# Another order for the steps of layer 0, on every engine at once

## The chip, the cores and the metric

The kernel runs on one core of one Trainium2 chip. The metric is the device time of one execution in microseconds (us); the median of several executions counts. The core has five instruction streams, each of which takes its instructions strictly in order: PE (TensorE, matmuls), DVE (VectorE), ACT (ScalarE), POOL (GpSimd) and SP (SyncE, which issues most of the DMAs). They wait for each other through semaphores.

## The reference

Two layers follow each other on an input of 8 batches x 512 rows x 256 values. Each normalises its input rows and adds to them the output of a token mixer and of a feed-forward part.

```
x  = L0_attn_x                                   # (8, 512, 256)
xn = layernorm(x)
x  = x + attention0(xn) + experts0(xn)           # layer 0
xn = layernorm(x)
x  = x + state_space(xn) + routed_attention(xn)  # layer 1
return x

attention0: q, k, v = rmsnorm(xn @ Wq), rmsnorm(xn @ Wk), rmsnorm(xn @ Wv); g = xn @ Wg
            gt = log_sigmoid(xn @ Wgt) / 16      # a log-decay for each of 16 heads and row
            # in chunks of 64 rows: S_t = exp(g_t) S_{t-1} + k_t^T v_t;  o_t = q_t S_t
            return (silu(g) * rmsnorm(o)) @ Wo
experts0:   the 2 best of 8 experts for each row, weighted by their softmax score:
            y = (silu(xs @ w1) * (xs @ w3)) @ w2, summed over the two experts
```

The change touches layer 0 alone.

## The kernel before

**How the work is cut.** Layer 0 takes the 8 batches one after another, each in 4 tiles of 128 rows. Within a tile the attention works on two chunks of 64 rows. The experts work on groups of two batches (4 groups): the rows of a group are sorted by expert into a scratch tensor in HBM of 23 tiles of 128 rows, each tile goes through one expert, and the results are gathered back.

**Steps.** The work of layer 0 is 3040 steps, each with a kind, a batch or group, and an index. A step belongs to one engine. The kinds that matter here:

- Attention, in the order of the data: `xn1` (normalised input, DVE L1207), `xt` (its transpose, PE), `qk` and `vg` (projections, PE), `qc`, `kc`, `vgc` (evictions, ACT), `qt`, `kt`, `qst` (transposes, PE L774 and L781), `dc` (decay factors, a scan on DVE, L1360), `sc` (scores, PE), `at` (scores times decay, DVE L1370), `ou` (outer products, PE), `kv` and `st` (the running state, DVE L1383, L1396, L1399), `cx` (the state's share of the output, PE), `o` (the output, PE), `oe` (eviction, ACT L1052), `ob` (transpose, PE L845), `sq` (ACT), `hs` (DVE), `hr` (ACT L1083 and L1085), `oc` and `og` (DVE), `ogt` (transpose, PE L852), `ogc` (ACT L1066), `wo` (output projection, PE).
- Experts: `sx` and `sca` (scaled rows and their scatter into sorted order, POOL L672 and L682), `ld` (a sorted tile is loaded, SP), `tt` (its transpose, PE L885), `up` and `dn` (matmuls with the expert's weights `WX`), `si` (SiLU, ACT L1099), `hd` (DVE L1421), `ht` (PE L899), `hc` (ACT), `yc` (ACT L1113, the tile's result `YS`), `yst` (stored, SP).
- Joining: `gad`, 16 for a group, gathers the expert rows back and adds them to `X` (POOL L692, an indirect DMA; each needs all 23 `yst` of the group). Then `ya` adds the attention's output (DVE L1427, needs both `gad` of its tile), `rs` takes the statistics (DVE L1433 to L1435), `rp` the reciprocal deviation (POOL L699), `xn` normalises (DVE L1442), `s2` is a product for layer 1's routing (DVE L1450), and `x1s`, `xns`, `ss` store the results (SP).

**What sets the order.** Nothing is planned when the kernel is built. The table `L0_ORDER` (L87) holds a number from 0 to 3039 for each step. `ordered_plan` (L345) sorts the steps by it, and each engine walks through the one list and issues its own steps. The list also assigns the 8 PSUM banks: `Banks` (L291) hands the bank that was freed first in the list to the next step that needs one. Buffers in SBUF are fixed (for example `XL` has 6 slots, `YS` 4, `dec` 2).

**Tables of ScalarE.** Exponentials and logarithms (`ga`, `gx`, `er`, `src`, `rf`, `hr`) and SiLU (`sg`, `si`) need different function tables. The kernel issues a load of the first kind (L2976, through `load_ln_exp`) when an exponential step follows a SiLU step; before a SiLU that follows an exponential the compiler puts one. So the number of table loads hangs on the order of these steps.

**The end of layer 0.** The engines meet at a barrier, and layer 1 starts (PE L2333, ACT L2976, DVE L2778).

## Time and profile before

| | |
|---|---|
| median of 3 runs | 1793.97 us (1791.50 to 1795.19) |
| profiled execution: first to last instruction | 1782.7 us |
| what lies around that span, from the median | 11.3 us |
| layer 0 in it: first matmul to layer 1's first matmul | 13.9 to 569.7 us |
| PE, DVE, ACT, POOL busy over the whole span | 92%, 84%, 75%, 76% |

The profile gives the times of one execution. It holds no total time of that execution besides its span, so the rest of the time is read as the difference from the median. "Busy" is the time in which an engine executes something; the granted clock (PEclk) is the share of its full speed that TensorE was given. All stretches below are in us from the start of the span. Layer 1 is not touched, and all rows but the last of the timeline are of layer 0.

### The profile page before, as it was taken

Reading aid. Unit: us, or ns where it says so; the run is one execution under the profiler, and the core shown is the slowest. Engines: PE = TensorE matmul, PEld = TensorE weight load, DVE = VectorE, ACT = ScalarE, POOL = GpSimd, SP = SyncE. Lnnn points to the kernel's source line nnn. Section 1 sums busy time; section 2 is a strip of 40 time slices with the busy share of each in tenths; the row PEclk is TensorE's granted clock in tenths of the full one; section 3 lists DMA queues with packets and bytes.
Section 4 is the critical chain, followed back from the end, with each engine's and each line's share of the span. In section 5 each row is a group of like instructions: output and inputs, shape, how many; then the busy total and the mean of one; then the engine's idle time right before and its main releaser. Section 6 shows DMA issues by size and latency. Waiting matters only on the chain.

```text
span 1782.7 us, 44372 instructions
## 1 busy us (share of the span) xinstructions
PE 1631.9 (92%) x13580; PEld 1005.0 (56%) x13580; DVE 1494.5 (84%) x2798; ACT 1330.3 (75%) x3259; POOL 1353.8 (76%) x1114
## 2 busy tenths in 40 slices
PE   6999899899884888799999999999999999999988
PEld 4576585685673354355456456456556555544645
DVE  6848758668565999989989999999989999998997
ACT  4867666666652867968978987888897897797765
POOL 2807707618634078998999899899899999889996
PEclk9999999999996989999999999999999999999999
DMA  9446445645465843374373455446535446445430
GB/s 283 153 131 139 141 141 140 163 148 122 132 177 135 218 139 94 109 202 107 121 195 95 143 137 131 126 133 149 150 105 147 121 124 175 102 143 155 113 95 25
DMA packets 164993, 247.65 MB, mean 139 GB/s; under 512 B 30776, under 2 KB 109304, under 8 KB 164760
## 3 DMA queue, kind: packets, MB, share of 16 engines
q1 hardware_dynamic: 152472, 228.02, 45.9%
q0 software_dynamic: 12288, 16.79, 4.6%
q8 instruction: 114, 1.87, 0.5%
q14 instruction: 119, 0.97, 0.2%
HBM read 168.08 MB, written 73.50 MB: 136 GB/s over the span
## 4 chain that ended last, share of the span: by engine, by line
PE 31%; DVE 11%; issue 9%; ACT 8%; POOL 6%; DMA 2%; SPq 1%; DVEq 0%; POOLq 0%; ACTq 0%
PE bank L2323 28%; POOL HB L2274 3%; DVE bank L2846 3%; PE bank L2423 3%; DVE HB L2846 2%; POOL HB L2280 2%; DVE SU L2818 2%; ACT bank L2636 1%; ACT PR L2674 1%; DVE HB L2851 1%; ACT PT L2558 1%; DVE rows L2793 1%; DMA BC<-ssm_scratch 1%; ACT PR L2667 1%; PE bank L2451 1%
## 5 line engine op out<-in xcount | busy, mean ns | idle before, releaser
L2274 POOL TENSOR_TENSOR HB<-DD,BC 128x512 f32<-128x512 f32 x512 | 642.0, 1282 | 98.7 <-DMA DD<-SU 45.7
L2636 ACT ACTIVATE bank<-DD,A 128x512 f32<-128x512 f32 x512 | 349.6, 694 | 116.7 <-DVE HB L2851 74.2
L2280 POOL TENSOR_TENSOR HB<-HB,BC 128x512 f32<-128x512 f32 x256 | 324.9, 1285 | 31.2 <-DVE HB L2846 29.8
L2846 DVE TENSOR_TENSOR_SCAN bank<-bank,HB 128x512 f32<-128x512 f32 x256 | 310.7, 1214 | 23.5 <-ACT bank L2636 18.0
L2846 DVE TENSOR_TENSOR_SCAN HB<-bank,HB 128x512 f32<-128x512 f32 x256 | 309.8, 1210 | 7.8 <-ACT bank L2636 4.6
L2851 DVE TENSOR_TENSOR HB<-bank,BC 128x512 f32<-128x512 f32 x256 | 175.1, 684 | 15.9 <-DVE bank L2846 0.9
L692 POOL DMA_INDIRECT X<-expert_out_scratch,slot x64 | 111.1, 1736 | 66.2 <-DMA expert_out_scratch<-YS 39.4
L2323 PE MATMUL bank<-HB,fold 128*32 128x512 f32 x1024 | 137.0, 607 | 22.4 <-POOL HB L2280 10.9
L2423 PEld LDWEIGHTS bank<-ident,PR 128*128 128x128 f32 x768 | 86.7, 142 | 83.4 <-issue 44.9
L2423 PE MATMUL bank<-ident,PR 128*128 128x128 f32 x768 | 114.6, 281 | 18.8 <-ACT PR L2674 7.4
L2323 PE MATMUL bank<-XT,edge 128*128 128x512 f32 x256 | 122.7, 613 | 2.2 <-ACT XT L2558 2.0
L2323 PE MATMUL bank<-Wv,XRT 128*128 128x512 f32 x256 | 121.0, 608 | 0.8 <-ACT PT L2558 0.7
L2323 PE MATMUL bank<-Ka,Qa 64*128 64x128 f32 (+1 forms) x768 | 109.1, 404 | 13.5 <-ACT PT L2558 3.2
L2323 PE MATMUL bank<-XRT,Wk 128*128 128x512 f32 x256 | 120.0, 599 | 0.9 <-ACT PT L2558 0.8
L2558 ACT ACTIVATE PT<-bank 128x512 f32<-128x512 f32 x192 | 109.1, 598 | 10.8 <-PE bank L2423 8.0
L2323 PEld LDWEIGHTS bank<-PT,Va 128*64 128x64 f32 x1536 | 83.1, 137 | 38.8 <-issue 28.2
L2323 PE MATMUL bank<-PT,Va 128*64 128x128 f32 x1536 | 102.4, 279 | 2.0 <-ACT PT L2558 1.7
L717 PE MATMUL bank<-WX,XLT 128*128 x368 | 94.2, 393 | 7.5 <-issue 7.5
L2667 ACT ACTIVATE PR<-bank,nmax 128x128 f32<-128x128 f32 x256 | 90.9, 375 | 12.4 <-DVE nmax L2874 8.9
L2323 PE MATMUL bank<-Wao,OT 128*128 128x256 f32 x384 | 94.0, 388 | 0.8 <-DVE OT L2893 0.8
L682 POOL DMA_INDIRECT sorted_scratch<-XSC,slot x64 | 81.1, 1268 | 17.8 <-issue 14.9
L2674 ACT ACTIVATE PR<-bank,nmax 128x512 f32<-128x512 f32 x128 | 87.3, 688 | 5.8 <-DVE nmax L2877 3.7
(286 smaller groups left out, 3584.1 us busy)
## 6 DMA issues: line engine op xcount, KB each, us to landing
DD<-dd_scratch SPq DMA_DIRECT2D x488, 128.0 KB, 3.2
ROW<-row_scratch SPq DMA_DIRECT2D x64, 256.0 KB
BC<-ssm_scratch SPq DMA_DIRECT2D x128, 128.0 KB, 3.9
US<-us_scratch SPq DMA_DIRECT2D x32, 512.0 KB, 4.9
dd_scratch<-SU SPq DMA_DIRECT2D x16, 1024.0 KB, 5.5
us_scratch<-SU SPq DMA_DIRECT2D x15, 1024.0 KB, 6.5
XL<-sorted_scratch SPq DMA_DIRECT2D x92, 128.0 KB, 2.4
expert_out_scratch<-YS SPq DMA_DIRECT2D x92, 128.0 KB, 1.8
```

Of the source, the lines that this page charges most:

```text
L692: pool.indirect_dma_start(X[:, b % 2, t], None, scr["expert_out"][g % 2], bass.IndirectOffsetOnAxis(slot[:, g % 2, x, c:c + 1], 0), comput ...
L717: return pe.matmul(out, lhsT, rhs, start=start, stop=stop)
L2274: done(pool.tensor_tensor(HB[:, c % HR], du, bc, ALU.mult), "dbu")
L2280: done(pool.tensor_tensor(h, h, bc, ALU.mult), "cg")
L2323: return pe.matmul(out, lhsT, rhs, start=start, stop=stop)
L2423: q = pe.transpose(bank[:, j * P:(j + 1) * P], PR[:, m % 2, j * P:(j + 1) * P], ident[:])
L2558: done(act.activation(dst, banks.of[made, b, i][:], ACT.Copy), copy)
L2636: done(act.activation(PD[n % 2][:], delta, ACT.Exp, scale=A[:, k:k + 1]), "dA")
L2667: done(act.activation(PR[:, m % 2, cols], banks.of["score", b, m][:, cols], ACT.Exp, bias=nmax[:, m % 4, j:j + 1], accum_out=sums[:, m // ...
L2674: done(act.activation(PR[:, m % 2], banks.of["score", b, m][:], ACT.Exp, bias=nmax[:, m % 4, 0:1], accum_out=sums[:, a, h:h + 1]), "exp")
L2846: done(dve.tensor_tensor_scan(h if n % 2 else dA, dA, h, 0.0, ALU.mult, ALU.add), "scan")
L2851: done(dve.tensor_tensor(HB[:, (NCH * b + n) % HR], PD[n % 2][:], bc, ALU.mult), "mult")
```

## The change

The 3040 numbers of `L0_ORDER` are others. No step is added or taken away, no instruction of a step changes, and the buffers have the same sizes. Since the table is long, its first lines stand for it:

```diff
 L0_ORDER = {
-    "x_ld": [0, 22, 97, 270, 505, 988, 1329, 1719],
-    "bn": [2, 3, 4, 1, 24, 23, 25, 26, 102, 104, 103, 101, 298, 272, 271, 300, 580, 579, 581, 570, 1107, 989, 990,
...
+    "x_ld": [0, 20, 51, 193, 372, 667, 751, 1346],
+    "xx": [3, 1, 4, 2, 6, 7, 5, 8, 1145, 1090, 1467, 1473, 1504, 1490, 1501, 1521, 1831, 2187, 2184, 2061, 2210,
...
```

What this does to the engines is seen in their instruction lists. `x16` and the like count instructions; `WX,HT` is the second matmul of an expert tile (`dn`), `QT,KT` is `sc`, `v,K` is `ou`, `Q2T,S` is `cx`, `AT,v` is `o`, `Wo,OGT` is `wo`, `ident,OT` is `ob`, `ident,O` is `ogt`, `ident,Q` is `qst`, `Wvg,XT` is `vg`.

PE, from the last expert tile of layer 0 on, before (27 rows follow it in layer 0; the first of them):

```order
L717 MATMUL bank<-WX,HT 128x256
L717 MATMUL bank<-QT,KT 64x128 x16
L717 MATMUL bank<-v,K 32x32 x24
L717 MATMUL bank<-Q2T,S 32x64 x16
L717 MATMUL bank<-v,K 32x32 x32
L717 MATMUL bank<-AT,v 32x64 x32
L717 MATMUL bank<-Q2T,S 32x64 x16
L852 MATMUL bank<-ident,O 128x128 x4
L717 MATMUL bank<-QT,KT 64x128 x16
```

The same place now (79 rows follow it in layer 0):

```order
L717 MATMUL bank<-WX,HT 128x256
L781 MATMUL bank<-ident,Q 128x128 x2
L717 MATMUL bank<-Wo,OGT 128x256 x2
L781 MATMUL bank<-ident,Q 128x128 x6
L852 MATMUL bank<-ident,O 128x128 x2
L717 MATMUL bank<-v,K 32x32 x16
L717 MATMUL bank<-Wvg,XT 128x512 x2
L717 MATMUL bank<-Wo,OGT 128x256 x2
L717 MATMUL bank<-Q2T,S 32x64 x16
L717 MATMUL bank<-v,K 32x32 x16
L717 MATMUL bank<-Wvg,XT 128x512 x2
```

Before, the heads of batch 7 and the output projections of batches 6 and 7 stood behind the last expert tile. Now all projections of batch 7 and most of the attention of batch 6 stand there too.

POOL, the end of layer 0, before. `L692` is `gad`, `L699` is `rp` (four of them for a batch), `L488` the end of layer 0:

```order
L692 DMA X<-expert_out_scratch,slot 128x256 x5
L699 TENSOR_TENSOR rstd<-ve,half 128x1 x7
L692 DMA X<-expert_out_scratch,slot 128x256 x15
L699 TENSOR_TENSOR rstd<-ve,half 128x1 x4
L692 DMA X<-expert_out_scratch,slot 128x256
L699 TENSOR_TENSOR rstd<-ve,half 128x1 x4
L488 UNCONDITIONAL_BRANCH
```

And now:

```order
L692 DMA X<-expert_out_scratch,slot 128x256 x6
L699 TENSOR_TENSOR rstd<-ve,half 128x1
L692 DMA X<-expert_out_scratch,slot 128x256 x3
L699 TENSOR_TENSOR rstd<-ve,half 128x1
L692 DMA X<-expert_out_scratch,slot 128x256 x3
L699 TENSOR_TENSOR rstd<-ve,half 128x1
L692 DMA X<-expert_out_scratch,slot 128x256
L699 TENSOR_TENSOR rstd<-ve,half 128x1 x7
L488 UNCONDITIONAL_BRANCH
```

Before, one gather of batch 7 stood behind four `rp` of batch 6. Now the last gather has all but one `rp` of batch 6 behind it.

ACT, a stretch in which `hr` and `sg` alternate (`L1083` and `L1085` are `hr`, `L1046` with `SG` is `sg`, `L1092` is the eviction of a transposed expert tile), as it is now:

```order
L1046 ACT_TABLE_LOAD
L1046 ACTIVATE SG<-VG 128x256
L1061 ACTIVATE SQ<-bank,fq 128x256
L2976 ACT_TABLE_LOAD
L1076 ACTIVATE lr<-ssq,eps 128x12
L1077 ACTIVATE rfac<-lr 128x12
L1083 ACTIVATE lh<-hs,eps 128x16
L1085 ACTIVATE hr<-lh,lfq 128x16
L1092 ACTIVATE XLT<-bank 128x256
L1052 ACTIVATE OT<-bank 128x2x64 x2
L1046 ACT_TABLE_LOAD
L1046 ACTIVATE SG<-VG 128x256
```

Over layer 0 ACT's list holds 30 table loads before and 62 now.

## Rows read from the trace of the kernel before

**Rows 1.** Stretches: busy us (instructions) of each engine, granted clock, DMA share, GB/s.

```profile
60.00:500.00 440.00, 406.60 (x5862) 298.74 (x5846) 291.01 (x935) 289.43 (x952) 234.38 (x191) 0.98 0.52 141
...
514.00:566.00 52.00, 29.41 (x678) 21.25 (x678) 38.25 (x119) 13.11 (x33) 33.62 (x24) 0.74 0.68 161
```

**Rows 2.** Timeline from the last expert result on: start, length, what [idle before, releaser].

```profile
513.56 0.83 ACT L1113 ACTIVATE YS<-bank 128x256 f32<-128x256 f32 x2 [0.42 <-PE bank L717]
...
518.34 1.59 POOL L692 DMA_INDIRECT X<-expert_out_scratch,slot  x1 [10.40 <-DMA expert_out_scratch<-YS]
...
557.31 1.60 POOL L692 DMA_INDIRECT X<-expert_out_scratch,slot  x1 [4.27 <-DMA X<-expert_out_scratch,slot]
...
561.25 0.42 DVE L1427 TENSOR_TENSOR X<-X,bank 128x256 f32<-128x256 f32 x1 [0.43 <-DMA X<-expert_out_scratch,slot]
...
564.98 0.43 DVE L1450 CUSTOM_DVE_ANT_0 prod<-XN,tok 128x256 f32<-128x256 f32 x1
...
569.69 1.94 PE L2333 MATMUL bank<-ident,edge 128*128 128x128 f32 x8 [14.56 <-PEq L84]
```

**Rows 3.** PE's groups of layer 0: busy us, mean ns | idle before, releasers.

```profile
L717 PE MATMUL bank<-Wqk,XT 128*128 128x512 f32 x128 | 63.1, 621 | 0.0
L717 PE MATMUL bank<-Wvg,XT 128*128 128x512 f32 x128 | 60.3, 601 | 0.1
...
L717 PE MATMUL bank<-AT,v 64*32 64x64 f32 x2048 | 38.2, 227 | 8.1 <-issue 7.2 <-DVE AT L1370 0.8
L717 PE MATMUL bank<-Wo,OGT 128*128 128x256 f32 x128 | 37.5, 429 | 5.4 <-ACT Q2T L1040 2.6 <-ACT OGT L1066 2.2 <-DVE AT L1370 0.4
...
L717 PE MATMUL bank<-QT,KT 32*64 32x128 f32 x1024 | 23.4, 285 | 3.6 <-issue 1.7 <-ACT QT L1034 0.7 <-ACT OGT L1066 0.5
L717 PE MATMUL bank<-Q2T,S 32*32 32x64 f32 x1024 | 22.0, 223 | 1.6 <-DVE S L1399 1.0 <-DVE AT L1370 0.3
...
L774 PE MATMUL bank<-ident,Qp 128*128 128x128 f32 x128 | 20.0, 288 | 1.2 <-DVE AT L1370 1.2
...
L781 PE MATMUL bank<-ident,K 128*128 128x128 f32 x64 | 11.9, 281 | 0.7 <-ACT bank L1002 0.7
...
L717 PE MATMUL bank<-v,K 64*32 64x32 f32 x896 | 11.8, 198 | 3.6 <-issue 1.4 <-DVE AT L1370 1.2 <-DVE v L1343 0.5
```

**Rows 4.** PE's longest waits between 60 and 500 us: total, times, longest.

```profile
PE bank L717 <- issue: 14.8, 9, 2.9
PE bank L885 <- DMA XL<-sorted_scratch: 6.0, 5, 1.9
PE bank L717 <- ACT Q2T L1040: 2.6, 1, 2.6
```

**Rows 5.** DVE's groups of layer 0.

```profile
L1360 DVE TENSOR_TENSOR_SCAN dec<-ROW,own_token 128x1024 f32<-128x1024 f32 x32 | 74.0, 2314 | 1.9 <-DMA ROW<-row_scratch 1.8
L1370 DVE TENSOR_TENSOR AT<-bank,dec 128x256 f32<-128x256 f32 x128 | 47.5, 415 | 9.5 <-PE bank L717 8.3 <-issue 0.2
...
L1450 DVE CUSTOM_DVE_ANT_0 prod<-XN,tok 128x256 f32<-128x256 f32 x32 | 13.7, 428 | 1.6
L1399 DVE TENSOR_TENSOR S<-sdec,kvm 128x64 f32<-128x64 f32 x56 | 13.6, 243 | 1.9
...
L1433 DVE BATCH_NORM_STATS2 st<-X 128x6 f32<-128x256 f32 x32 | 13.5, 422 | 0.3
L1442 DVE TENSOR_SCALAR XN<-X,mv,rstd 128x256 f32<-128x256 f32 x32 | 13.3, 434 | 3.9 <-POOL rstd L699 3.7
...
L1383 DVE TENSOR_TENSOR kvm<-bank,own_half 128x64 f32<-128x64 f32 x56 | 10.9, 219 | 10.4 <-PE bank L717 10.2
...
L1434 DVE BATCH_NORM_AGGREGATE mv<-st 128x2 f32<-128x6 f32 x32 | 5.8, 182 | 1.1
...
L1435 DVE TENSOR_SCALAR ve<-mv 128x1 f32<-128x1 f32 x32 | 4.9, 154 | 1.1
```

**Rows 6.** ACT's table loads of layer 0: the first group of three.

```profile
L2976 ACT ACT_TABLE_LOAD x15 | 19.2, 1283 | 0.3
```

More of the change, by code:

```diff
@@ L131 @@
-    "ktc": [106, 123, 110, 130, 287, 288, 376, 377, 389, 782, 784, 792, 964, 892, 970, 984, 1450, 1590, 1556, 1530,
[40 rows of a table removed]
-    "qst": [112, 192, 196, 202, 275, 276, 325, 326, 678, 795, 945, 841, 997, 1021, 1049, 1050, 1260, 1507, 1687,
-        1595, 1716, 1780, 1789, 1860, 2287, 2358, 2435, 2437, 2523, 2521, 2526, 2525],
-    "qsc": [120, 199, 200, 203, 282, 281, 343, 356, 685, 802, 954, 842, 1022, 1023, 1051, 1052, 1262, 1508, 1699,
[11 rows of a table removed]
-    "ogt": [322, 333, 364, 353, 928, 936, 1019, 998, 1119, 1279, 1515, 1364, 1632, 1635, 1748, 1720, 1863, 2147,
-        2175, 2168, 2359, 2443, 2448, 2439, 2518, 2880, 2879, 2910, 2950, 2971, 2975, 2993],
@@ new lines @@
+    "agg": [13, 38, 74, 247, 422, 723, 792, 1444],
[4 rows of a table added]
+    "xtv": [22, 59, 203, 380, 806, 1011, 1583, 1751],
+    "xta": [23, 58, 204, 390, 808, 1060, 1587, 1750],
[3 rows of a table added]
+    "smc": [26, 66, 218, 411, 836, 1079, 1639, 1764],
+    "ga": [27, 72, 221, 420, 875, 1088, 1672, 1766],
+    "gm": [28, 67, 227, 414, 842, 1083, 1648, 1765],
+    "vgc": [34, 63, 42, 46, 150, 172, 230, 278, 437, 642, 739, 676, 898, 929, 960, 973, 1443, 1486, 1540, 1537, 1688,
[25 rows of a table added]
+    "src": [96, 209, 346, 839, 1618, 1728, 2126, 2646],
@@ new lines @@
+    "rf": [98, 314, 835, 1086, 1566, 1925, 2427, 2855],
+    "rst": [100, 213, 351, 844, 1623, 1731, 2152, 2652],
+    "qtc": [119, 104, 190, 101, 292, 289, 283, 348, 863, 888, 1065, 1054, 1036, 1001, 1168, 1212, 1739, 1715, 1807,
+        1896, 1986, 1984, 2044, 2100, 2543, 2446, 2587, 2567, 2858, 2783, 2885, 2838],
+    "fk": [106, 396, 840, 1381, 1629, 2181, 2596, 2862],
+    "ktc": [143, 145, 107, 188, 200, 211, 353, 366, 854, 829, 858, 819, 1117, 1345, 1312, 1356, 1594, 1633, 1548,
[6 rows of a table added]
+    "qst": [122, 117, 114, 120, 290, 279, 335, 350, 1046, 864, 1213, 1165, 1344, 1347, 1395, 1328, 1770, 1777, 1928,
[3 rows of a table added]
@@ new lines @@
+    "rld": [132, 124, 168, 161, 229, 224, 284, 319, 381, 399, 586, 630, 1050, 1007, 1191, 1237, 1646, 1655, 1679,
+        1693, 1884, 1990, 2056, 2115, 2219, 2278, 2520, 2487, 2676, 2681, 2764, 2746],
+    "qsc": [130, 129, 126, 134, 297, 308, 343, 373, 1070, 903, 1223, 1170, 1352, 1354, 1403, 1335, 1776, 1786, 1939,
[25 rows of a table added]
+    "sca": [207, 215, 197, 186, 240, 294, 272, 255, 233, 248, 323, 262, 277, 329, 312, 307, 536, 678, 565, 612, 665,
[23 rows of a table added]
+    "ogt": [332, 355, 417, 445, 1121, 1105, 1315, 1306, 1393, 1357, 1380, 1428, 1790, 1879, 1917, 1926, 2408, 2405,
+        2517, 2241, 2602, 2663, 2614, 2769, 2860, 2865, 2847, 2849, 2963, 2977, 2996, 3013],
```

21 lines of the change are left out of this document (4 added, 17 removed), and 334 rows, old and new, of the table L0_ORDER.

## The prediction

> **What bounds the kernel now.** I read the busy time by stretches first, then PE's waits, then the timeline of layer 0's end. Between 60 and 500 us PE is busy 406.6 of 440 us (92%), DVE and ACT 66% each, POOL 53% [rows 1]: layer 0 goes at PE's pace there, and an order can give back at most the idle 33.4 us, of which 14.8 us carry no releaser ("issue"), 6.0 us are waits for expert tiles and 2.6 us one wait for a transposed query [rows 4]. The end is another matter. The last expert result is evicted at 514.4 us, layer 1's first matmul starts at 569.7 us [rows 2], so 55.3 us pass; in 514 to 566 PE is busy only 29.4 us, at a granted clock of 0.74 instead of 0.98, and DVE 38.3 us [rows 1]. POOL begins its gathers at 518.34 us after 10.4 us of waiting for the experts' stores, and each takes about 1.6 us, or 1.9 us with its issue; the last starts only at 557.31 us, behind four `rp` of batch 6, and 3.9 us later `ya` of that tile starts with what hangs on it, up to the last product at 564.98 us [rows 2]. So the end of layer 0 is bound by a chain over the gathers and the last heads, with PE short of work.
>
> **What the change does there.** I count the steps behind the last `yc` in both lists and price PE's with the groups of layer 0 [rows 3] (busy time over the number of steps). New behind it are: 4 `qk` at 63.1/32 = 1.97 (7.9 us), 4 `vg` at 1.88 (7.5), 4 `qt` at 0.63 (2.5), 8 `o` at 38.2/64 = 0.60 (4.8), 3 `wo` at 1.17 (3.5), 4 `cx` at 0.69 (2.8), 3 `sc` at 0.73 (2.2), 6 `ou` at 0.37 (2.2), and 18 transposes of two matmuls (7 `qst`, 4 `kt`, 4 `ob`, 3 `ogt`) at 11.9/32 = 0.37 (6.7). That is 40.1 us of PE work that now comes after the last expert tile, on top of some 23 us that were there. In the stretch before, PE's idle 8% and the overlap of neighbouring groups about offset each other, so I take 40 us of time for it: the last expert tile is ready 40 us earlier, at 474.4 us, with everything else as it was. The 16 gathers then run beside 63 us of PE work instead of 23, and only one `rp` of batch 6 stands ahead of the last.
>
> **What is late next: DVE.** DVE's steps behind the last `yc` are, from [rows 5]: 4 scans at 2.31 (9.2 us), 24 `at` at 47.5/128 = 0.37 (8.9), 14 `kv` at 0.19 (2.7), 14 `st` of two operations at 0.24 each (6.7), 65 operations on 128x256 values at 0.42 (27.0: `v2`, `qs`, `ya`, `oc`, `hs`, `og`, `xn`; the row of `xn` stands for them), 14 `rs` at 0.42 + 0.18 + 0.15 = 0.76 (10.6), 15 `s2` at 0.43 and a register read, some 0.5 (7.6). Together 73 us. The same sum for before is 41 us, of which 38.3 us are measured [rows 1]. So DVE, not PE with its 63 us, sets the end now. At 90 to 95% of DVE's time this takes 77 to 81 us; I take 80, and 4.7 us from the last product to layer 1 as now [rows 2].
>
> **The stretch before it.** PE's work is the same and only in another order. Of the 33.4 us idle, I expect the 6.0 us of waiting for expert tiles to go: before, 23 of the 92 tile loads stand in the list with under 3 us of PE work between them and their transpose, now 4 do. I take 2 us for the other named waits: the "issue" ones in front of each group's first expert matmul come behind the load of the expert numbers into PE's registers, which stands as directly in PE's list as before, so they stay. Gain 8 us; bounds: 0 (another wait takes each place) and 25 us (all idle time goes but the 2 to 3 us at each of the four register loads).
>
> **Table loads.** ACT's list has 62 where it had 30: 32 more at 1.283 us [rows 6], 41 us of ACT time. ACT has room: 34% of 60 to 500 us is idle, 151 us [rows 1]. They cost where a chain back to PE is short. 13 of the new order's 30 loads before a SiLU stand before the SiLU of an expert tile (4 of 14 before), and at every one of them at least 2.5 us of other PE work lies between that tile's `up` and its `ht`. The chain is load 1.28, SiLU 0.28, `hd` 0.29 and three handovers, about 2.2 us. So the loads are covered, narrowly in two places. And from the start to PE's 80th us of work DVE has some 20 us more to do than before, so it is nearly full there. I take 3 us for both together; bounds 0 and 41.
>
> The Trainium skill (ScalarE: Activation LUTs, What ACT_TABLE_LOAD costs) says that a switch of tables costs the load of 1283 ns and a drain of some 1380 ns, 2.66 us together, and its rules tell authors to group the functions by table. The trace agrees with the load's length; the 15 loads of [rows 6] have 0.3 us idle before them in total, so no such drain shows as idle time. By the page's figure the estimate for 32 loads would be 85 us of ACT time instead of 41.
>
> **The sum.** Last expert tile: 514.4 - 40 - 8 + 3 = 469.4 us. End of layer 0: 469.4 + 80 + 4.7 = 554.1 us instead of 569.7: 15.6 us less, I say 15. Layer 1 is as it was. The profiled span goes from 1782.7 to 1768 us, and the median, 11.3 us above the span, from 1793.97 to 1779 us.
>
> **Rivals.**
> - *DVE is no fuller than it was.* In 514 to 566 us it was busy 38.3 of 52 us, 74% [rows 1]. With that share, 73 us of work, scaled by 38.3/41 to 68 us, take 92 us; layer 0 ends at 469.4 + 92 + 4.7 = 566 us, 4 us less: 1790; without the 8 us in front 1798. For it: the last heads hang on one another through PE, ACT and DVE. Against it: two batches are now in flight there instead of the last pieces of one, and before it was the gathers that held DVE up.
> - *The middle gains too.* The new list leaves room for transfers: all 32 decay loads have at least 4.7 us of PE work between the load and its scan (before, 8 had under 4.5), and all 32 `ya` at least 7 us behind their last gather (before, 7 had under 4). If PE's idle time in the middle falls by 20 us instead of 8, the end comes 27 us earlier: 1767.
> - *Slower, by the table loads.* If each load stands exposed in a chain that PE waits for, it costs its 1.283 us. 15.6 + 3 us of gain without them are used up from 15 exposed loads on. With all 32 exposed the result is 1794 - 19 + 41 = 1816, with 24 of them 1806. For it: ACT works strictly in order, and a load stands in front of all evictions behind it, not only of its own SiLU; eviction by ACT frees PSUM banks, of which there are eight in the order of the list. Against it: PE's waits for ACT are small now (2.6 us for the largest named) [rows 4], and the median distance from `up` to `ht` is 2.7 us of PE work where 1 to 2.2 are needed. By the skill's figure of the same section (2.66 us a switch) 7 exposed switches would do, as an estimate.
> - *The order makes no difference.* Both lists are balanced, PE's work is the same, and the time falls together at the barrier: 1794. For it: 92% busy leaves little. Against it: the 22.6 us in which PE idles between 514 and 566 us need work that the old list had used up, and the new one has it.
>
> **How the numbers follow.** Chances: forecast 0.42, middle gains too 0.22, DVE no fuller 0.17 (spread over 1786 to 1800), table loads 0.11, no difference 0.08. The likeliest is 1779. The range from 1764 to 1797 holds the first two, most of the third and the fourth with no difference; the loads' case is left out. What a measurement can tell from no change is 0.2%, 3.6 us: below 1790.4 is faster, above 1797.6 slower. Faster: 0.42 + 0.22 + half of the 0.17, with something off for surprises, 0.71; same 0.14; slower 0.15.
>
> **What would show it.** Right, if the last `YS` eviction is at 465 to 475 us, layer 1's first matmul at 550 to 558 us; if between them DVE is busy 85 to 95%, the granted clock is above 0.9 for most of it, the last gather starts at least 15 us before the end, and PE waits less than 2 us for `XL`. Wrong, if PE's idle time between 60 us and the last tile is above 33 us (with ACT named as releaser: the table loads; with DVE before 100 us: its fuller start), or if DVE stands at 75% behind the last tile with PE or ACT as releasers. ACT's table loads should number 62 at 1283 ns in any case.

## The result, and the profile after

The changed kernel is slower, by about 1%. Its median was 1812.12 us (4 runs), that of the kernel before in the same session 1794.58: a ratio of 1.0105 (95% interval 1.0062 to 1.0148). A second session of it gave 1.0078 (1.0052 to 1.0104). I had forecast 1779 us, a ratio of 0.992.

The trace of before is of an execution faster than its median. In each of the four executions of the changed kernel 1.7 to 1.9 us lie around the span (1805.35 us in all for the span of 1803.5), so most of the 11.3 us that I took to lie around the span of before was the distance between that execution and the median. The two traces are therefore further apart (20.8 us) than the medians (12 and 18 us in the two sessions).

The profiled execution has a span of 1803.5 us, 20.8 more than before. All of it is layer 0's: layer 1's first matmul stands at 590.51 us instead of 569.69, and what follows takes 1213 us in both. The busy time by stretches of the changed kernel (the first two rows answer to [rows 1]; the third is the tail of the changed kernel; columns as there):

```profile
60.00:500.00 440.00, 399.31 (x5368) 290.90 (x5367) 265.43 (x858) 311.80 (x935) 239.84 (x195) 0.96 0.52 140
514.00:566.00 52.00, 40.51 (x893) 26.62 (x877) 37.93 (x114) 31.81 (x92) 29.79 (x21) 0.93 0.56 117
505.00:587.00 82.00, 61.10 (x1357) 40.65 (x1355) 62.61 (x209) 40.53 (x120) 36.09 (x30) 0.92 0.55 131
```

PE is busy 7 us less between 60 and 500, and 11 us more between 514 and 566, at a clock of 0.93 instead of 0.74. So the tail did fill as I had thought, and the loss lies ahead of it. Where, a split shows; the same two stretches of before, then of after:

```profile
20.00:180.00 160.00, 150.77 (x2160) 104.83 (x2160) 112.59 (x373) 111.75 (x366) 75.33 (x60) 1.00 0.59 167
180.00:500.00 320.00, 294.95 (x4116) 217.71 (x4116) 212.24 (x688) 208.06 (x682) 175.98 (x146) 0.97 0.52 143
```

```profile
20.00:180.00 160.00, 138.12 (x1782) 94.62 (x1782) 101.38 (x354) 100.53 (x305) 81.12 (x69) 0.93 0.56 167
180.00:500.00 320.00, 297.02 (x3843) 217.13 (x3842) 191.00 (x620) 236.50 (x715) 167.24 (x130) 0.98 0.54 141
```

From 20 to 180 us PE is busy 12.7 us less, and at a clock of 0.93 instead of 1.00; from 180 on the two are alike. PE is busy less although it has the work. Its longest waits in the changed kernel's start, from 14 to 165 us (the 13.8 us of the first row are the wait for the first input, as before):

```profile
PE bank L728 <- DVE edge L1207: 16.3, 2, 13.8
PE bank L717 <- issue: 8.1, 4, 2.9
PE bank L885 <- DMA XL<-sorted_scratch: 5.1, 3, 4.1
PE bank L717 <- DVE AT L1370: 3.9, 2, 3.3
```

The timeline of the end (answering to [rows 2]): last `YS`, first gather, last gather, last product's second instruction (of ACT, POOL, POOL and DVE), and layer 1's first matmul.

```profile
504.51 0.36 ACT L1113 ACTIVATE YS<-bank 128x256 f32<-128x256 f32 x1
...
508.92 1.58 POOL L692 DMA_INDIRECT X<-expert_out_scratch,slot  x1 [6.79 <-DMA expert_out_scratch<-YS]
...
555.73 1.57 POOL L692 DMA_INDIRECT X<-expert_out_scratch,slot  x1 [0.43 <-issue]
...
585.77 0.08 DVE L1450 DVE_READ_ACCUMULATOR2_ANT S<- 128x1 f32 x1
...
590.51 1.73 PE L2333 MATMUL bank<-ident,edge 128*128 128x128 f32 x7 [9.32 <-PEq L84]
```

The last tile is ready at 504.9 us instead of 514.4, only 9.5 us earlier and not 45; from it to layer 1 it is 85.6 us, where I had said 84.7. The last gather starts 35 us before the end. ACT's table loads in layer 0, after the very first (answering to [rows 6]):

```profile
L2976 ACT ACT_TABLE_LOAD x31 | 39.8, 1283 | 0.5
...
L1046 ACT ACT_TABLE_LOAD x17 | 21.8, 1283 | 0.3
...
L1099 ACT ACT_TABLE_LOAD x13 | 16.7, 1283 | 0.2
```

**A measure of progress.** To see when a loss is made, I count PE's work at full speed. For each kind of instruction I take the busy time of one in the faster quarter of its runs in the trace of before; over the list this gives 442.6 us for layer 0 in either order. A mark of 100 is the moment at which PE has passed 100 us of it, which was at 132.4 us before and 162.6 us after. The table gives each kernel's delay against the first trace of before, in us. Its short names are those of the experiments below. Two traces of one kernel differ in it by up to 6 us (rows C and C'; and row F4 at mark 100 is still the order of before, 5 us late), so smaller differences mean nothing. The first trace of before is itself an early one: the five others that keep its order up to mark 100 (E4, F4, G2, K4, K5) are 1.0 to 5.2 us late there, 3.5 in the mean, so some 3 us of every delay are that trace's.

| | 60 | 100 | 180 | 300 | 400 | end |
|---|---|---|---|---|---|---|
| C changed, C' again | 19.7, 18.7 | 30.1, 27.0 | 17.1, 14.5 | 22.3, 16.8 | 24.0, 18.0 | 20.8, 18.0 |
| E1 start of before (300 steps) | 10.7 | 19.9 | 7.8 | 12.9 | 11.8 | 14.4 |
| E2 start of the change (440 steps) | 19.6 | 24.2 | 28.2 | 28.4 | 25.0 | 26.7 |
| E3 changed, no SiLU | 20.0 | 28.2 | 14.8 | 20.7 | 21.9 | 22.3 |
| E4 before, no SiLU | 1.0 | 4.7 | 5.4 | 6.0 | 3.7 | 3.2 |
| F1 late residual loads | 19.1 | 25.8 | 13.3 | 22.1 | 27.6 | 25.9 |
| F2 and early decay rows | 20.0 | 27.1 | 14.7 | 20.0 | 21.8 | 21.2 |
| F3 later expert tiles | 20.3 | 35.5 | 23.2 | 29.0 | 32.6 | 29.4 |
| F4 before until 1240 | 0.5 | 5.2 | 4.9 | 29.7 | 34.9 | 32.9 |
| G1 half scans, G3 short scalings | 11.6, 10.8 | 20.5, 19.4 | 7.9, 7.6 | 13.2, 14.6 | 17.4, 15.8 | 17.3, 16.2 |
| G4 both | 12.2 | 20.1 | 6.9 | 12.7 | 14.9 | 10.8 |
| G2 half scans in before | 1.6 | 1.0 | 4.0 | 3.2 | 2.5 | 2.7 |
| K1, K2 one place each | 16.8, 21.6 | 26.3, 27.7 | 13.8, 15.4 | 18.6, 19.9 | 20.2, 20.0 | 18.2, 18.1 |
| K3 three places | 17.0 | 24.9 | 12.4 | 16.7 | 18.1 | 15.1 |
| K4 before, gathers | -0.5 | 3.5 | 4.1 | 5.5 | 3.8 | 2.6 |
| K5 tail only | -0.3 | 3.2 | 4.0 | 1.0 | 14.3 | 40.2 |

So the change loses 27 to 30 us up to mark 100 (some 24 to 27 beside the mean of those five), wins 6 to 9 us of it back up to mark 400 (13 up to mark 180, of which 4 to 7 are lost again), and its tail from there is worth nothing (-3 to 0 us). From 20 to 180 us of the span PE passes 139.1 us of full-speed work before and 114.0 after. Of the missing 25.1 us, 12.7 are idle time (9.2 to 21.9) and 12.8 are work that runs slower than full speed (11.0 to 23.8), of which some 9.5 are the clock (the sum over slices of 10 us of busy time by one minus the granted clock; 0 before).

### The profile page after: what moved, and what is told of

It reads as the page before. It is cut to its first block, busy times and chain, and to the rows that moved or that the text cites. A ratio compares the mean times of both kernels' runs of the same rounds, so it can differ in the third digit from the quotient of the medians.

```text
span 1803.5 us, 44403 instructions
## 1 busy us (share of the span) xinstructions
PE 1643.6 (91%) x13580; PEld 1005.8 (56%) x13580; DVE 1483.4 (82%) x2798; ACT 1368.2 (76%) x3291; POOL 1352.3 (75%) x1114
## 4 chain that ended last, share of the span: by engine, by line
PE 30%; DVE 11%; issue 9%; ACT 8%; POOL 7%; DMA 1%; SPq 0%; DVEq 0%; POOLq 0%; ACTq 0%
PE bank L2323 26%; POOL HB L2274 4%; DVE bank L2846 3%; DVE HB L2846 3%; POOL HB L2280 2%; PE bank L2423 2%; DVE SU L2818 2%; ACT bank L2636 2%; ACT PR L2674 1%; DVE HB L2851 1%; ACT PT L2558 1%; ACT PR L2667 1%; DMA BC<-ssm_scratch 1%; PE bank L2451 1%; DVE nmax L2877 0%
## 5 line engine op out<-in xcount | busy, mean ns | idle before, releaser
L2846 DVE TENSOR_TENSOR_SCAN bank<-bank,HB 128x512 f32<-128x512 f32 x256 | 310.9, 1214 | 23.8 <-ACT bank L2636 18.8
L692 POOL DMA_INDIRECT X<-expert_out_scratch,slot x64 | 108.4, 1693 | 85.6 <-DMA expert_out_scratch<-YS 36.5
L672 POOL TENSOR_SCALAR XSC<-edge,weight 128x256 f32<-128x256 f32 x64 | 72.3, 1136 | 45.4 <-DVE weight L1327 42.7
L2323 PEld LDWEIGHTS bank<-PT,Va 128*64 128x64 f32 x1536 | 83.1, 137 | 38.8 <-issue 29.0
L2667 ACT ACTIVATE PR<-bank,nmax 128x128 f32<-128x128 f32 x256 | 90.6, 373 | 12.4 <-DVE nmax L2874 9.1
L717 PE MATMUL bank<-WX,XLT 128*128 x368 | 97.3, 396 | 2.5 <-issue 2.3
```

What stands on the lines that cost most here:

```text
L692: pool.indirect_dma_start(X[:, b % 2, t], None, scr["expert_out"][g % 2], bass.IndirectOffsetOnAxis(slot[:, g % 2, x, c:c + 1], 0), comput ...
L717: return pe.matmul(out, lhsT, rhs, start=start, stop=stop)
L2323: return pe.matmul(out, lhsT, rhs, start=start, stop=stop)
L2667: done(act.activation(PR[:, m % 2, cols], banks.of["score", b, m][:, cols], ACT.Exp, bias=nmax[:, m % 4, j:j + 1], accum_out=sums[:, m // ...
L2846: done(dve.tensor_tensor_scan(h if n % 2 else dA, dA, h, 0.0, ALU.mult, ALU.add), "scan")
```

## The experiments

In E1 and E2 the table of numbers has 14 more lines, so a line of layer 0 and later reads 14 higher there (L731 is L717).

### E1 and E2: where the loss is made

```diff
-plan = changed order
+plan = steps 0 to 299 as before, then all others in the changed order       # E1
+plan = steps 0 to 439 as changed, then all others in the order of before    # E2
```

> The first 300 steps of layer 0 stand in the order of before (in its trace this is the time up to about 85 us), and the other 2740 in the order of the changed kernel. Against the kernel before, in us at 1794: theory A (the time is lost in the first 120 us, by the order there: the changed kernel is 25 to 33 us behind at equal PE work from then on, and its end gives some of it back): 1780 to 1792, the first expert result at 95 to 105 us. Theory B (the 32 further table loads cost PE's time all over the layer): the hybrid has 64 loads, so 1808 to 1815. Theory C (expert tiles mixed with other matmuls cost PE more time than in a row, PE's busy time in layer 0 rose by 12 us): 1800 to 1808.

> The mirror image: the first 440 steps in the order of the changed kernel (up to about 115 us in its trace), the rest in the order of before, with 30 table loads. Theory A: the delay of the start stays, 1810 to 1825, since the end of before gives nothing back. Theories B and C: 1793 to 1800.

E1: 1.0074 (1.005 to 1.0098), layer 0 ends at 584.1 us. E2: 1.0121 (1.008 to 1.0162), 596.4 us. E2 shows that the changed start alone is enough: 19.6 us at mark 60, which lies within its 440 steps, 24 at mark 100, and they stay to the end. E1 shows that the old order of the first 300 steps does not avert the loss: PE loses 19 us up to mark 100 all the same, at another place. It doesn't clear those 300 steps in the changed order. PE's longest waits of E1 from 20 to 180 us:

```profile
PE bank L731 <- DVE AT L1384: 6.8, 1, 6.8
PE bank L899 <- DMA XL<-sorted_scratch: 6.0, 4, 4.1
```

The first of them is DVE's own work, and no other engine's. All engines from 74 to 88 us (columns as in [rows 1]), then the steps of DVE ahead of that `AT`, then PE:

```profile
74.00:88.00 14.00, 6.98 (x254) 5.23 (x260) 13.69 (x46) 6.91 (x21) 11.87 (x10) 0.84 0.33 116
```

```profile
81.37 2.28 DVE L1374 TENSOR_TENSOR_SCAN dec<-ROW,own_token 128x1024 f32<-128x1024 f32 x1
...
84.47 2.28 DVE L1374 TENSOR_TENSOR_SCAN dec<-ROW,own_token 128x1024 f32<-128x1024 f32 x1
...
86.99 1.41 DVE L1384 TENSOR_TENSOR AT<-bank,dec 128x256 f32<-128x256 f32 x4
```

```profile
87.55 1.16 PE L731 MATMUL bank<-QT,KT 32*64 32x128 f32 x32 [6.84 <-DVE AT L1384]
```

DVE is busy 13.69 of 14 us there and waits for nobody: it works through batch 1's routing, the statistics of the next input and two scans. Up to mark 100 DVE is busy 83.1 us before (to 132.4 us), 102.8 us in the changed kernel (to 162.6) and 104.2 us in E1 (to 152.3): both lists ask some 20 us more of DVE ahead of the same PE work.

My theory of the start (late residual loads and decay rows) expected 1780 to 1792 us from E1 and was wrong.

### E3 and E4: the table loads

```diff
-SILU_STEPS = {"sg", "si"}
+SILU_STEPS = set()
-act.activation(SG[:, t], ..., ACT.Silu)
+act.activation(SG[:, t], ..., ACT.Copy)      # and the same in si
```

> The changed order, with the SiLU of layer 0 replaced by a copy of the same size (the output is another), so that layer 0 needs a single function table: 62 table loads become 1 or 2. Theory B: at least 20 us faster than the changed kernel, 1785 to 1792. Theories A and C: 0 to 8 us faster, 1804 to 1812.

> The order of before with the same replacement of SiLU by a copy: 30 table loads become 1 or 2. This is the baseline of the run above: all theories expect 1785 to 1794. The distance between the two runs is the cost of the order without any table loads: theory A and C 15 to 20 us, theory B 0 to 5 us.

E3: 1.0107 (1.0055 to 1.0159); E4: 0.9978 (0.9955 to 1.0). With one table load left in layer 0 the changed order is as slow as with 62. The rival of the table loads falls: 32 more loads, 41 us of ACT's time, cost nothing that can be measured (the interval of E3 alone spans some 9 us to either side; its delays up to mark 180 are those of C and C' within 2.5 us).

### F1 to F4: the places that the first theory and its rivals name

```diff
-"xx": [3, 1, 4, 2, 6, 7, 5, 8, 1145, ...]
+"xx": [all eight at 400, 1145, ...]                         # F1, F2
-"sr" 87, "src" 92, "rst" 99    (batch 0)
+"sr", "src", "rst" at 38                                    # F2
-"ld", "tt", "tc", "up", "si", "hd", "ht", "hc", "dn", "yc", "yst" of group 0
+the same, 130 places later (less from place 500 on, 0 from 700)   # F3
+plan = steps 0 to 1239 as before, then the changed order     # F4
```

> The changed order, with the eight loads of the residual rows of batches 0 and 1 (the step xx, on SP's queue) moved from places 1 to 8 of the list to place 400, all other steps as they were. In the changed kernel these eight stand ahead of the input load of batch 1, whose rows PE then waits 2.5 us for (to 32.1 us); from 20 to 60 us of PE work the changed kernel is 3.5 to 12 us behind, at 100 us of work 25 us. Theory A (the loss is made at the start, by what stands late in SP's queue): the wait at 30 us goes, PE is 2 to 5 us earlier up to 60 us of work, and 2 to 5 us of it are left at the end of layer 0: 1807 to 1810 us. Theory C (POOL's sort of group 0 is not done when PE's list wants the expert tiles): the gain is there at 60 us of work and is used up by 120, since POOL's scatters set that place: 1810 to 1813. Theory D (DVE has 10 to 18 us more to do than before up to 100 us of PE work): as C.

> As the run with the late residual loads, and besides the chain that brings the decay rows of batch 0 to the chip's memory (the product sr, its eviction src on ACT, the store rst) moved from places 87 to 99 of the list to place 38, right behind the log-decay it needs, as before the change. In the changed kernel that store leaves SP at 46.5 us instead of 28.7, and the first decay scan is at 53 us instead of 37. Theory A: the first scan comes at 37 to 45 us, PE's wait of 3.3 us for AT at 61 us goes, PE is 8 to 12 us earlier at 60 us of work than in the changed kernel, and most of this is left at the end: 1800 to 1805 us. Theory C: the scatters of group 0 begin and end where they did (54 to 99 us), PE waits for the first expert tiles as before: at 120 us of work no more than 3 us are won: 1809 to 1812. Theory D: the scans come earlier, but DVE's amount of work is the same, and it is 85 to 97% busy from 50 to 90 us: 3 to 6 us, 1806 to 1809.

> The changed order, with the whole chain of group 0's expert tiles (load, transpose, both products, SiLU, evictions, store) moved back in the list by 130 places at its start, by less from place 500 on and by nothing from 700 on; all other steps keep their order. So some 20 us of PE work of batches 1 and 2 comes ahead of the first tile, which then stands behind 94 us of PE work instead of 76. Theory C (POOL needs some 45 us for the 16 scatters, the changed list leaves 28 us of PE work from the first to the last of them, and PE, in order, stands before the tiles): PE's waits for XL at 107 us and the half clock behind them go, and 8 to 15 us are won between 80 and 120 us of work; 5 to 12 us are left at the end: 1800 to 1807 us. Theories A and D: the waits turn up at DVE's steps of batch 1 instead, and the loss at 120 us of work stays within 4 us of the changed kernel's 33: 1809 to 1816.

> The first 1240 of the 3040 steps in the order of before (all of group 0's expert tiles and the start of the gathers of group 0), the rest in the changed order, with the changed kernel's tail. 1240 steps are some 222 us of PE work, to about 250 us of the span. Theory A, C and D alike put the whole loss ahead of that place, so up to 240 us of work the times of before stand. What then comes tells the rest of the prediction apart. If the changed list is worth behind that place what I predicted (tail 15 us), layer 0 ends at 553 to 560 us and the time is 1777 to 1785. If it is worth what the other splice left over (start of the changed order and rest of before: end of layer 0 at 596.4; changed order throughout: 590.5), 6 us: 1787 to 1789. If a second loss lies at the seam or behind it: 1793 or more.

F1: 1.0075 (1.0051 to 1.01); F2: 1.0108 (1.0083 to 1.0133); F3: 1.0154 (1.0129 to 1.018); F4: 1.0148 (1.0123 to 1.0174). F1 removes the wait at 30 us and is 2 to 4 us ahead of the two traces of the changed kernel at mark 20 (0.4 us late instead of 4.5 and 2.5), and no more than they at mark 60. F2 wins nothing. F3, made to cure the wait for tiles, cured it (PE doesn't wait for `XL` from 14 to 165 us) and is worse by 5 us or more at mark 100: PE waits for DVE's `AT` (6.6 us), `HS` (5.0) and `v` (1.8) instead, and DVE is busy 104 us up to that mark. So the wait for tiles is not what the start costs. F4 was the most telling: with the start as before it makes no loss up to mark 180, then one of 25 us between 180 and 300, where the two orders meet. There the third sort of the list is squeezed: POOL is given some 19 us of PE work (at the prices of the prediction) for the scalings and scatters of group 2, which take it 40 us, and DVE, in order, stands for a `rp` that is queued behind them. DVE's longest waits of F4 from 240 to 310 us, PE's from 240 to 320, and POOL's last rows of that sort:

```profile
DVE XN L1442 <- POOL rstd L699: 11.9, 1, 11.9
DVE edge L1207 <- POOL XSC L672: 7.9, 3, 4.2
```

```profile
PE bank L717 <- DVE kvm L1383: 8.8, 1, 8.8
PE bank L717 <- DVE M L1267: 4.2, 1, 4.2
```

```profile
304.66 0.97 POOL L682 DMA_INDIRECT sorted_scratch<-XSC,slot  x1 [0.30 <-issue]
305.94 0.97 POOL L682 DMA_INDIRECT sorted_scratch<-XSC,slot  x1 [0.30 <-issue]
306.92 1.06 POOL L662 TENSOR_TENSOR rstd<-ve,half 128x4 f32<-128x4 f32 x1
307.95 1.07 POOL L699 TENSOR_TENSOR rstd<-ve,half 128x1 f32<-128x1 f32 x2
```

PE waits for DVE's `kvm`, DVE for POOL's `rstd`, POOL for nothing: it is working through its list. This is POOL as the bound of a stretch, though PE's wait names DVE; DVE is busy only 31.5 of the 70 us from 240 to 310, where in E1 it was full.

### The same coupling in the start of the changed kernel

DVE, from 53 to 66 us, then POOL at the same time:

```profile
53.33 4.47 DVE L1360 TENSOR_TENSOR_SCAN dec<-ROW,own_token 128x1024 f32<-128x1024 f32 x2
57.71 0.55 DVE L1350 TENSOR_TENSOR Q<-Qp,ER 128x256 f32<-128x256 f32 x1
58.19 1.07 DVE L1370 TENSOR_TENSOR AT<-bank,dec 128x256 f32<-128x256 f32 x3
63.08 0.91 DVE L1207 TENSOR_SCALAR edge<-edge,mv,rstd 128x256 f32<-128x256 f32 x2 [3.82 <-POOL XSC L672]
63.92 0.21 DVE L1383 TENSOR_TENSOR kvm<-bank,own_half 128x64 f32<-128x64 f32 x1
64.04 0.41 DVE L1370 TENSOR_TENSOR AT<-bank,dec 128x256 f32<-128x256 f32 x1
```

```profile
53.51 11.27 POOL L672 TENSOR_SCALAR XSC<-edge,weight 128x256 f32<-128x256 f32 x8 [11.54 <-DVE weight L1327]
```

Batch 2's normalised input (`xn1`, L1207) goes into the buffer from which POOL still scales batch 0's rows, eight scalings in a row. DVE stands there 3.8 us, and behind it stands the `at` for which PE waits 3.3 us (the row in the first section). The eight take 11.27 us instead of 8 x 0.93 = 7.4, since the first falls into two scans of DVE and takes 4.94 us. Before, POOL makes four scalings, then a scatter, and DVE waits for none of them in the start.

### G1, G3, G4, G2: is it DVE or POOL?

```diff
-tensor_tensor_scan(dec[:, t % 2], ROW[:, t % 2], own_token[:], ...)
+n = H // 2 if b < 2 else H                                   # G1, G4, G2
+tensor_tensor_scan(dec[:, t % 2, 0:n], ROW[:, t % 2, 0:n], own_token[:, 0:n], ...)
-tensor_scalar(XSC[:, n % SXS], XN1[:, b % XNS, t], weight, ...)
+w_ = D // 4 if g == 0 else D                                 # G3, G4
+tensor_scalar(XSC[:, n % SXS, 0:w_], XN1[:, b % XNS, t, 0:w_], weight, ...)
```

> The changed kernel itself, run beside the three others of this group as their reference: its ratio to the kernel before was 1.0105 (1.0062 to 1.0148); expected 1.008 to 1.013, the layer 0 end at 588 to 596 us. In its trace the stretch from 20 to 180 us is to have about 22 us of PE idle time, as in the first trace; if it doesn't, the loss is not a property of the order.

> The changed order, with the decay scans of batches 0 and 1 (8 of 32) over 8 of the 16 heads only; the decays of the other heads of these batches are left at zero, so that part of the attention is left out. Each scan takes about 1.15 instead of 2.31 us, and DVE has 9.2 us less to do before the first expert tiles. Theory D (DVE, in order, is the engine that PE waits for between 57 and 105 us, since the changed order has 10 to 18 us more DVE work ahead of PE's 100th us of work): PE is 7 to 15 us earlier at 120 us of work than in the changed kernel, the waits for AT at 61 us (3.3) and near 98 to 102 us shrink to under 1 us, and the end of layer 0 comes 6 to 12 us earlier: 1798 to 1804 us. Theory C (POOL's 16 scatters of group 0 end at 97 to 99 us whatever DVE does): the wait for the tiles stays and grows: no more than 3 us: 1807 to 1812.

> The changed order, with the 16 scalings that POOL makes ahead of the scatters of group 0 over 64 of the 256 columns only (the other columns of the sorted rows of this group are zero or old values, so that the experts' result for batches 0 and 1 is not computed in full). Each takes some 0.3 instead of 0.94 us, and POOL's sort of group 0 is 8 to 11 us shorter and ends at 88 to 91 us instead of 99. Theory C: the wait for XL (4.1 us at 107 us) goes, the half clock behind it too, and the end comes 5 to 10 us earlier: 1800 to 1806. Theory D: DVE is what holds PE until 102 us, the tiles are only the last in a row of waits: 0 to 4 us: 1807 to 1812.

> Both cuts together in the changed order: half scans in batches 0 and 1, short scalings in group 0. Theories C and D together (two chains, DVE's and POOL's, end within a few us of each other, so neither alone gives much): each cut alone gives at most 4 us, both together 12 to 20: 1792 to 1800 us, and the stretch from 20 to 180 us has under 14 us of PE idle time instead of 22. If D alone holds: as the half scans alone within 3 us. If neither holds (the loss is PE's own, from handovers and the clock): 1807 or more.

> The order of before, with the decay scans of batches 0 and 1 over 8 of the 16 heads only (the decays of the other heads of these two batches are left at zero, so that part of the attention is left out), as was done in the changed order, where it took 0.2 to 0.6% of the time away (ratio 1.0036 with it, 1.0078 without). If DVE is what holds PE in the crowded start of the changed order and not in that of before (where PE waits for DVE under 1 us from 20 to 100 us), before gains 0 to 2 us: ratio 0.999 to 1.000. If a DVE relief of 9 us is worth as much in any order, it gains 6 to 8 us: ratio 0.996 to 0.997, and the half scans say nothing on the change.

Again: 1.0078 (1.0052 to 1.0104). G1: 1.0036 (1.002 to 1.0052). G3: 1.0055 (1.0032 to 1.0078). G4: 1.0047 (1.0027 to 1.0068). G2, the half scans in the order of before: 0.9985 (0.9964 to 1.0005). Each cut alone wins 7 to 9 us by mark 60, and both together win no more. Both shorten the same burst; with PE's wait for the tiles left in place, it stays open whether they are one cause or are capped by the next wait. In whole time only G1's interval just clears that of the changed kernel run beside it (1.0052 to 1.0104); those of G3 and G4 overlap with it. The first eight scalings of G1, G3 and G4:

```profile
51.33 9.08 POOL L672 TENSOR_SCALAR XSC<-edge,weight 128x256 f32<-128x256 f32 x8 [11.55 <-DVE weight L1327]
```

```profile
50.83 7.53 POOL L672 TENSOR_SCALAR XSC<-edge,weight 128x64 f32<-128x64 f32 x8 [11.55 <-DVE weight L1327]
```

```profile
53.01 5.44 POOL L672 TENSOR_SCALAR XSC<-edge,weight 128x64 f32<-128x64 f32 x8 [11.55 <-DVE weight L1327]
```

So G1 doesn't separate DVE from POOL, as I had meant it to: a shorter scan also lets POOL's scaling start sooner. G3, which shortens operations of POOL alone, is the one that shows POOL. G2's interval reaches from nothing to most of G1's gain, so whether DVE's relief is worth less in the old order stays open. Past mark 60 none of them wins more, and in all three PE still waits some 4 us for the tiles at mark 75 to 80.

### K1 to K3: do the waits add up?

```diff
-"xn1" of batch 2: 175, 176, 184, 189; "xt" of batch 2: 194, 199
+the four at 198, then the two "xt"                           # K1, K3
-"x_ld" of batch 4: 372
+389, behind ten tile loads instead of five                   # K2, K3
+"xx" of batches 0 and 1 at 400                               # K3
```

> The changed order, with the four steps xn1 of batch 2 (DVE) moved from places 175 to 189 of the list to place 198, behind six of batch 0's steps at and two outer products' evictions, and the two transposes of that input (PE) right behind them; all else as it was. In the changed kernel DVE stands 3.8 us at 57 to 61 us for POOL's scalings there, and PE 3.3 us for AT. Theory P (each coupling of this kind costs its wait, and more in the slower clock behind it): PE's wait for AT at 60 us falls under 1 us, and 3 to 6 us are left at the end of layer 0: ratio to before 1.005 to 1.007, 1803 to 1807 us. Theory R (the next wait takes its place: DVE is 90% busy from 60 to 100 us and is late all the same): the wait goes, but at 100 us of full-speed PE work no more than 1 us is won: ratio 1.008 to 1.010.

> The changed order, with the input load of batch 4 (SP) moved from place 372 of the list to 389, behind the first ten expert tile loads instead of behind the first five. In the changed kernel the sixth load is issued at 106.2 us, behind that input load, and PE waits 3 to 4 us for it (at 107 us). Theory S: that wait falls under 1.5 us, and 2 to 5 us are left at the end: ratio 1.005 to 1.008, 1803 to 1808 us. Theory R: the tile loads themselves (six at once, some 3 to 4 us from issue to landing) or the scatters before them set the wait: it stays above 2.5 us, and the ratio is 1.008 to 1.010.

> The changed order with all three small moves: the inputs of batch 2 behind the steps at (as in the first run), the input load of batch 4 behind the first tile loads (as in the second), and the eight residual loads of batches 0 and 1 at place 400 (as in the run with the late residual loads). Fifteen of 3040 steps are moved. Sum of places (P, S and X add up): PE's idle time from 20 to 180 us falls from 22 to 12 to 15 us, the difference at 100 us of full-speed PE work from 27 to 30 to 12 to 18 us, and the end of layer 0 comes 9 to 15 us earlier: ratio 1.000 to 1.004, 1794 to 1801 us. Theory R (each removed wait is followed by the next): under 7 us in all: ratio 1.005 to 1.009.

K1: 1.0103 (1.0076 to 1.0129). K2: 1.0076 (1.0048 to 1.0105). K3: 1.0066 (1.0043 to 1.0089). They don't add up: the next wait takes the place of each one removed. PE's longest waits from 40 to 150 us, in K1, K2, and K3:

```profile
PE bank L885 <- DMA XL<-sorted_scratch: 4.4, 3, 3.7
PE bank L728 <- DVE edge L1207: 3.1, 1, 3.1
```

```profile
PE bank L717 <- DVE AT L1370: 7.5, 3, 3.8
PE bank L717 <- issue: 6.4, 5, 1.8
PE bank L717 <- DVE v L1343: 2.8, 1, 2.8
```

```profile
PE bank L717 <- issue: 7.7, 4, 2.9
PE bank L717 <- DVE v L1343: 5.4, 1, 5.4
PE bank L728 <- DVE edge L1207: 3.1, 1, 3.1
PE bank L717 <- DVE AT L1370: 3.0, 2, 2.1
```

(Of K1 these are the second and third row; 7.5 us of "issue" stand ahead.) In K1 the wait for `AT` at 60 us is gone, and PE waits 3.1 us for the transposed input instead, for the same scalings. In K2 the wait for the tile is gone, and DVE's `v` and `AT` are late. PE's idle time is 22 us from 20 to 150 us in K2 and K3 both. K3 keeps some 3 us of what it moved.

### K4 and K5: the tail

```diff
-gad(3,5) at 2927, gad(3,13) at 3008, behind rp of batch 6
+gad(3,5) at 2899, gad(3,13) at 2979, ahead of it             # K4, in the order of before
+plan = steps 0 to 2499 as before, then the changed order     # K5
```

> The order of before, with two of the 3040 steps moved: the first gather of the last tile to be joined (gad, POOL) ahead of the five before it, and its second gather ahead of the four rp of batch 6. In the kernel before the second one starts at 557.31 us, 4.3 us after POOL is free, since the first into the same rows was issued at 548.35 only. If the chain over the last gather sets the end of layer 0, as my prediction says of the kernel before, it starts at 550 to 553 us and layer 1's first matmul is 3 to 5 us earlier, at 565 to 567: ratio 0.997 to 0.999, 1788 to 1792 us. If DVE's own work is what ends last, as the changed kernel's tail suggests, it is within 1.5 us: ratio 0.999 to 1.001.

> The first 2500 of 3040 steps in the order of before (through the sort of the last group, up to just ahead of its first expert tile), the rest in the changed order. The last expert tile then stands behind 535 instead of 546 us of PE work at the prices of my prediction (that is a quarter of the 40 us that the whole change moves behind it), and no early loss is made. The prediction's rule (moved work leaves at its price, the tail grows by what DVE has more) gives 8 us earlier for the tile and 5 to 6 us longer behind it, with the gathers beside more PE work: 2 to 4 us faster, ratio 0.998 to 0.999. The rule as corrected by the first comparison (moved work leaves at three quarters of its price, since the dense expert tiles that stay run faster than their mean price) gives 0 to 1 us: ratio 0.9995 to 1.0005. A loss at the seam, with the tiles directly behind the sort (8 us of PE work between them instead of 19), would give 1.002 to 1.005 and a wait for XL at some 465 us.

K4: 0.9982 (0.9963 to 1.0001). The last gather starts at 553.73 us in a trace that is 3.8 us late at mark 400; the end is 2.6 us late, so the tail gains 1.2 us there. It is the fastest kernel here that does all of the work, 1788.49 us beside 1791.53, at the edge of what can be told from no change; it doesn't show that the last gather's chain set the end, and leans to DVE's own work.

K5: 1.0212 (1.0182 to 1.0242), the slowest. It had no early loss, and lost at its seam what I had only named as a side case. Two PE rows from 450 us on:

```profile
PE bank L845 <- ACT OT L1052: 17.7, 1, 17.7
PE bank L885 <- DMA XL<-sorted_scratch: 14.9, 1, 14.9
```

POOL's sort of group 3 ran from 420 to 467 us, whatever the list said, and the list now had 8 us of PE work behind it instead of 19: PE stood 14.9 us before the first tile. Then the sixteen gathers and the heads of batch 6 met, and PE stood 17.7 us for an eviction; what ended that wait further back I didn't follow. K5 therefore can't price the tail. It shows what a sort costs whose first reader comes too early. The 17.7 us stay unexplained.

## Why the prediction was wrong, step by step

**The step that failed** is the one in which I let "the stretch before it" be the same work in another order, and took 3 us "for both together", table loads and DVE's fuller start. That term measured 27 to 30 us by mark 100, some 24 to 27 of them beyond the early trace of before. Of its two causes the table loads are worth none (E3, E4). The other, DVE's fuller start, I had counted rightly and priced at next to nothing: 20 us more DVE work, I wrote, and up to mark 100 it is 102.8 us instead of 83.1. I called DVE "nearly full" there and let that cost almost nothing. In E1 a full DVE was simply late: PE stood 6.8 us for an `AT` behind 14 us of DVE's unbroken work.

What I had not seen at all is POOL: the changed list gives POOL's sort of group 0 27 us of PE work from its first to its last scatter where the old one gave 47 (prices of the prediction), at 42 to 45 us of POOL's time, and puts `xn1`, `rp` and the tile loads behind it in three in-order queues. I had checked distances for table loads, decay loads and gathers, but not for the sort, which is the longest of POOL's items.

How far this is shown: that the first 440 steps of the changed order are enough for the loss is shown (E2). That shortening POOL's burst is worth 7 to 9 us by mark 60 is shown by G3. That POOL alone can hold PE is shown by the rows of F4 (a loss of 25 us) and by K5's wait of 14.9 us for tiles; both also differ from before in all else behind their seam. But the sort's room is not the whole cause. From the first scaling to the first tile it has, in us of PE work at the prices of the prediction, 51 before, 42 in the changed kernel, 49 in E1 and 54 in F3: E1 and F3 give it about as much as before and lose 20 and 35.5 us by mark 100, with DVE as full as in the changed kernel. How the loss divides between DVE's own list and POOL's burst, which work on each other, stays open. That 40 to 50% of it is PE's own slowness behind its waits comes from the comparison of the traces. Not shown is a single repair: each place moved back alone, and three together, won 0 to 5 us. The rest of the early loss, some 20 us at mark 100 with the burst shortened, I can place (waits for `AT`, for `issue`, for `XL` between 85 and 111 us, DVE 9.7 of 10 us busy from 80 to 90), but no run took it away. One more place shows in the traces: from 20 to 180 us DVE stands 10.7 us for input rows from DMA, instead of 2.3, and POOL's sort, which hangs on DVE's `weight`, begins at 53.5 us instead of 43.1. But for F1, which shortened the first of these waits, no run tests it.

**The moved work was priced too high.** 40.1 us of PE work went behind the last tile. The kernel before passed the mark of the changed kernel's last tile (392) at 481.4 us and its own last tile's at 513.6: 32 us, not 40. Prices from groups carry each group's slow runs in them; what stays in that stretch, dense expert tiles, runs faster. That is 8 us of the error, and with it the tail's gain on paper falls from 10.6 us to 2 or 3.

**The middle's size came out, its reason did not.** I said 8 us, 6.0 of them by waits for expert tiles that would go, and from mark 100 to the last tile the changed kernel regains 7. But between 60 and 500 us PE waits 6.6 us for tiles instead of 6.0, and its idle time is 40.7 us instead of 33.4. From 180 on the waits for tiles did fall, from 4.2 to 1.4 us, and waits for DVE's `HS` came in their place (5.7 us); PE is idle 23.0 us there instead of 25.0. That the size fits is luck.

**The tail's length was right, its worth not**: 85.6 us from the last tile (forecast 84.7). DVE is busy 62.6 of 82 us there, 76%, not 90 to 95%, and its last product ends 4.7 us before layer 1 as forecast. Two errors cancelled. The durations of DVE's operations behind the last tile do add up to my 73 us, but each starts before the one ahead of it ends (0.42 us long, 0.35 us apart), so they fill only 62.6 us; and DVE was no fuller than before. That the length came out at 85.6 us is luck too. The rival "DVE is no fuller" described its share better than the forecast did.

**Signs.** I had written that PE's idle time above 33 us between 60 us and the last tile would show me wrong, with DVE named before 100 us for the fuller start. It is 41 us from 60 to 500 us, and DVE is named at 61 us. The sign was right; of the ways to be slower I had given 0.11 to the table loads, none to DVE's fuller start and none to POOL.

The sum as it was: last tile 481.4 + 0.8 (with its eviction) + 30 (start) - 7 (middle) = 505.2 (504.9 measured); 504.9 + 85.6 = 590.5. Of the 36.4 us between this and my 554.1, 27 are the start (30 instead of 3), 8 the price of the moved work, and one each the middle and the tail. The 30 holds some 3 us by which the trace of before is early.

## What to carry to other kernels

Before an order is called balanced, sum each engine's work ahead of the same mark of PE's work, in both orders, and not over the whole layer: 20 us more of DVE ahead of PE's 100th us were the warning here, and I had the number. Then lay the longest item of each in-order queue beside the list: a sort that takes POOL 42 us needs room up to its first reader, and nothing urgent behind it in POOL's queue. Room for the sort alone is not enough, as F3 shows. A wait row names the last link only: in F4 PE "waiting for DVE" was DVE waiting for POOL, in E1 it was DVE alone, and only DVE's own rows tell the two apart. Sum an engine's work by the time that it fills, not by its durations, where they overlap, and price moved work by the stretch that it leaves, not by its group's mean.
